# Sharing score banks among edge tiles, and issuing the mixed heads' transfers from GpSimd

### Which function is being tuned?

```python
def _L1_attn_ref(x, W_qkv, b_qkv, W_out, b_out):
    H, Hd = 16, 16                       # x: 1 x 4096 x 256
    slopes = jnp.power(2.0, 8.0*jnp.arange(0, -H, -1, dtype=jnp.float32)/H)
    qkv = x @ W_qkv.T + b_qkv
    ...
    scores = jnp.einsum('bhqd,bhkd->bhqk', q, k)/math.sqrt(Hd)
    rel = jnp.abs(pos[None, :] - pos[:, None])
    probs = jax.nn.softmax(scores - slopes[:, None, None]*rel, axis=-1)
    out = jnp.einsum('bhqk,bhkd->bhqd', probs, v)
    ...
    return out @ W_out.T + b_out
```

### Which lines change?

Where a head reaches n tiles, an edge tile of keys after the core's own queries can meet only some of the four query tiles, the last ones, and an edge tile before them only the first ones. `near_units` gives each such edge tile the range of query tiles within reach and puts two of them, whose ranges do not overlap, into one bank. A unit is now a tuple of one or two pieces. Scores and values of a piece are multiplied over its query tiles alone; the exponential still covers the bank. The transfers of keys and queries of the mixed heads are issued by GpSimd, in its own order and with its own waits, and SyncE keeps those of the even heads and the weight rows.

```diff
+def pieces_of(t, first=0, end=OWN_TILES):
+    return (t, first, end)
+
+def near_units(h):
+    n = sides(h)
+    if OWN_TILES+2*n >= TILES: return [(pieces_of(t),) for t in range(TILES)]
+    after = {t: t-n for t in range(max(n+1, OWN_TILES), OWN_TILES+n)}
+    before = {TILES-d: n-d for d in range(max(n-2, 1), n+1)}
+    cut = []
+    for t, first in after.items():
+        fits = [u for u, last in before.items() if last < first]
+        u = min(fits, key=lambda u: first-before[u])
+        cut.append((pieces_of(t, first, OWN_TILES), pieces_of(u, 0, before.pop(u)+1)))
+    cut += [(pieces_of(u, 0, last+1),) for u, last in before.items()]
+    met = {t for unit in cut for t, _, _ in unit}
+    return [(pieces_of(t),) for t in near_tiles(h) if t not in met]+cut
...
-    rows = [[(h, t) for h in stream for t in near_tiles(h)] for stream in MIXED]
+    rows = [[(h, unit) for h in stream for unit in near_units(h)] for stream in MIXED]
...
         @block.sync
...
-                if piece == 3: load_mixed_keys(FIRST_HEADS[:2], first_mixed_keys_loaded)
-                if piece == 4: load_mixed_keys(FIRST_HEADS[2:], first_mixed_keys_loaded)
-
-                if piece == EVEN_PIECES//2+1:
-                    for s, h in enumerate(FIRST_HEADS): load_queries_of(h, s, 0, first_queries_loaded)
-                if piece == 6: load_mixed_keys(MIXED_HEADS[4:6], late_mixed_keys_loaded)
-                if piece == 7: load_mixed_keys(MIXED_HEADS[6:], late_mixed_keys_loaded)
-
-            sp.wait_ge(scores_ready, groups_of(END_OF_ROUND[EVEN_ROUNDS-1]))
-            for h in LATE_HEADS: load_queries_of(h, SECOND_HEADS.index(h), 1, late_queries_loaded[h])
-
-            sp.wait_ge(scores_ready, groups_of(END_OF_ROUND[LAST_ROUND[EARLY]]))
-            load_queries_of(THIRD, 0, 0, late_queries_loaded[THIRD])
 
         @block.gpsimd
...
+            for n in range(PART_SLOTS): pool.wait_ge(stored[n], 16*stores_of(n, PART_BLOCKS))
+            for piece, heads, loaded in ((2, FIRST_HEADS[:2], first_mixed_keys_loaded), (3, FIRST_HEADS[2:], first_mixed_keys_loaded)):
+
+                pool.wait_ge(scores_ready, groups_of(END_OF_ROUND[piece*PIECE_ROUNDS-1]))
+                load_mixed_keys(heads, loaded)
+
+            pool.wait_ge(scores_ready, groups_of(END_OF_ROUND[TILES-1]))
+            for s, h in enumerate(FIRST_HEADS): load_queries_of(h, s, 0, first_queries_loaded)
+            pool.wait_ge(scores_ready, groups_of(END_OF_ROUND[6*PIECE_ROUNDS-1]))
+            load_mixed_keys(MIXED_HEADS[4:], late_mixed_keys_loaded)
+
+            pool.wait_ge(scores_ready, groups_of(END_OF_ROUND[EVEN_ROUNDS-1]))
+            for h in LATE_HEADS: load_queries_of(h, SECOND_HEADS.index(h), 1, late_queries_loaded[h])
+
+            pool.wait_ge(scores_ready, groups_of(END_OF_ROUND[LAST_ROUND[EARLY]]))
+            load_queries_of(THIRD, 0, 0, late_queries_loaded[THIRD])
...
                     if t >= OWN_TILES:
-                        mm = pe.matmul(out, keys, before, start=True, stop=True)
+                        for t, first, end in pieces:
+                            asked = slice(first*P, end*P)
+                            mm = pe.matmul(out[:, asked], keys if len(pieces) == 1 else mixed_tile(h, t), before[:, asked],
+                                    start=True, stop=True)
...
-                    mm = pe.matmul(out_strips[STRIP*s:STRIP*s+STRIP, SEAT[h][1], :],
-                            head_strip(V_all, t, h), probs[:, unit//3%4, unit%3*BANK:(unit%3+1)*BANK],
-                            start=r == FIRST_ROUND[h], stop=r == LAST_ROUND[h], tile_position=(0, STRIP*s))
+                for turn in range(2):
+                    for s, h, pieces in ROUNDS[r]:
+                        unit = MET.index((r, s, h, pieces))
+                        if turn < len(pieces):
+                            t, first, end = pieces[turn]
+                            mm = pe.matmul(out_strips[STRIP*s:STRIP*s+STRIP, SEAT[h][1], first*P:end*P], head_strip(V_all, t, h),
+                                    probs[:, unit//3%4, unit%3*BANK+first*P:unit%3*BANK+end*P],
+                                    start=r == FIRST_ROUND[h], stop=r == LAST_ROUND[h], tile_position=(0, STRIP*s),
+                                    skip_group_check=True)
```

More of the change, by code:

```diff
@@ L94 @@
 SEAT = {h: (s, n%2) for part in STREAMS for s, stream in enumerate(part) for n, h in enumerate(stream)}
+def pieces_of(t, first=0, end=OWN_TILES):
[13 more added lines that the diff above has]
+    return [(pieces_of(t),) for t in near_tiles(h) if t not in met]+cut
 def rounds_of():
-    even = [[(s, stream[n], t) for s, stream in enumerate(STREAMS[0])] for n in range(2) for t in range(TILES)]
-    rows = [[(h, t) for h in stream for t in near_tiles(h)] for stream in MIXED]
+    even = [[(s, stream[n], (pieces_of(t),)) for s, stream in enumerate(STREAMS[0])] for n in range(2) for t in range(TILES)]
+    rows = [[(h, unit) for h in stream for unit in near_units(h)] for stream in MIXED]
     mixed = [[(s, *row[r]) for s, row in enumerate(rows) if r < len(row)] for r in range(max(map(len, rows)))]
@@ L105 @@
 ROUNDS = rounds_of()
-MET = [(r, s, h, t) for r, row in enumerate(ROUNDS) for s, h, t in row]
+MET = [(r, s, h, unit) for r, row in enumerate(ROUNDS) for s, h, unit in row]
 END_OF_ROUND = list(itertools.accumulate(len(row) for row in ROUNDS))
@@ L2174, in _ @@
             for n in range(PART_SLOTS): sp.wait_ge(stored[n], 16*stores_of(n, PART_BLOCKS))
[L2175 to L2182, removed]
             for piece in range(EVEN_PIECES):
@@ L2210, in _, with load_mixed_keys, load_queries_of, mixed_tile @@
             pool.wait_ge(rows_cleared, 1)
+            def load_mixed_keys(heads, loaded):
+                for h in heads:
+                    at = MIXED_AT[h]
+                    for first, tiles in runs_of(h):
+                        load_head_keys(pool, D, S, h, first, tiles, mixed_keys[:, at*P:(at+tiles)*P], loaded)
+                        at += tiles
+            def load_queries_of(h, s, half, loaded):
+                load_head_queries(pool, D, S, h, query_rows[:, half, :, s, :], slope_diag[:, half, s], loaded)
+            for n in range(PART_SLOTS): pool.wait_ge(stored[n], 16*stores_of(n, PART_BLOCKS))
[10 more added lines that the diff above has]
+            load_queries_of(THIRD, 0, 0, late_queries_loaded[THIRD])
         @block.tensor
         def _(pe):
+            def mixed_tile(h, t):
+                at = (MIXED_AT[h]+near_tiles(h).index(t))*P
+                return mixed_keys[0:ROWS, at:at+P]
             def score_group(n):
@@ L2217, in score_group @@
                 for unit in range(*GROUPS[n]):
-                    r, s, h, t = MET[unit]
+                    r, s, h, pieces = MET[unit]
+                    t = pieces[0][0]
                     half = SEAT[h][1]
+                    before, after = (query_rows[0:ROWS, half, sign, s, :] for sign in range(2))
+                    out = scores[:, n%2, unit%3, :]
                     if r < EVEN_ROUNDS:
@@ L2234, in score_group @@
                             if h not in FIRST_HEADS: pe.wait_ge(late_queries_loaded[h], 16*HALF_LOADS)
[L2235 to L2238, removed]
+                        keys = mixed_tile(h, t)
                     if t >= OWN_TILES:
-                        mm = pe.matmul(out, keys, before, start=True, stop=True)
+                        for t, first, end in pieces:
+                            asked = slice(first*P, end*P)
+                            mm = pe.matmul(out[:, asked], keys if len(pieces) == 1 else mixed_tile(h, t), before[:, asked],
+                                    start=True, stop=True)
                     else:
@@ L2249, in meet_values @@
             def meet_values(r):
-                for s, h, t in ROUNDS[r]:
-                    unit = MET.index((r, s, h, t))
+                for s, h, pieces in ROUNDS[r]:
                     if r == FIRST_ROUND[h]:
```

### What did one profiled run look like?

One profiled execution on the slowest core, in us unless ns is written; L12 is line 12 of the kernel. 1 busy time (PEld: TensorE's weight loads), 2 busy tenths in 40 slices (PEclk: granted clock), 3 DMA queues, 4 the chain that ended last, 5 costly groups with the idle time before them and its releaser, 6 DMA issues. The chain is left out here.

```text
span 1131.1 us, 17186 instructions; the slowest of 8 cores (1122.0 to 1131.1 us)
## 1 busy us (share of the span) xinstructions
PE 1010.5 (89%) x6507; PEld 776.5 (69%) x6507; DVE 587.4 (52%) x1204; ACT 613.9 (54%) x812; POOL 353.0 (31%) x362
## 2 busy tenths in 40 slices
PE   0679999999999999995799999969999998999494
PEld 0568999999999999894599999958732321322363
DVE  4756666666666666424465655379800071130685
ACT  1366555555555555522655445234378787898231
POOL 2455555555555555421221100033400000000140
PEclk9989999999999999987799999968878898999998
DMA  7200000000000030001000000016645534100000
GB/s 213 56 15 11 10 11 11 11 10 10 10 11 10 11 90 3 1 1 26 7 1 2 1 1 1 1 42 167 157 87 132 116 82 94 36 12 1 14 1 20
DMA packets 36816, 42.30 MB, mean 37 GB/s; under 512 B 4715, under 2 KB 31211, under 8 KB 36619
## 3 DMA queue, kind: packets, MB, share of 16 engines
q1 hardware_dynamic: 36731, 41.17, 14.6%
HBM read 33.55 MB, written 7.60 MB: 36 GB/s over the span
## 5 line engine op out<-in xcount | busy, mean ns | idle before, releaser
L2290 ACT ACTIVATE probs<-scores 128x1536 f32<-128x1536 f32 x132 | 186.3, 1450 | 39.2 <-PE scores L2240 28.6
L502 PE MATMUL pf_out<-f_values,f_probs 128*128 128x65 f32 x1536 | 184.5, 274 | 0.0
L502 PEld LDWEIGHTS pf_out<-f_values,f_probs 128*128 128x128 f32 x1536 | 183.2, 194 | 0.0
L546 ACT ACTIVATE f_probs<-pf_scores 128x768 f32<-128x768 f32 (+2 forms) x136 | 105.3, 774 | 132.1 <-PE pf_scores L487 128.2
L383 POOL TENSOR_TENSOR f_probs<-f_probs,seen 128x512 f32<-128x512 f32 x128 | 146.2, 1162 | 36.5 <-ACT f_probs L546 36.2
L2257 PE MATMUL out_strips<-probs,V_all 128*32 128x512 f32 x792 | 114.9, 651 | 0.0
L487 PE MATMUL pf_scores<-queries_high,f_key_parts 128*128 128x384 f32 (+2 forms) x272 | 99.6, 369 | 9.2 <-ACT f_probs L546 6.7
L487 PE MATMUL pf_scores<-queries_low,f_key_parts 128*128 128x384 f32 (+2 forms) x272 | 90.2, 334 | 0.0
L1181 ACT ACTIVATE hidden<-p_h,b 128x512 f32<-128x512 f32 x64 | 44.2, 690 | 76.2 <-PE p_h L1134 74.2
L610 DVE TENSOR_TENSOR f_products<-pf_qk,f_turns 128x512 f32<-128x512 f32 x132 | 84.0, 681 | 2.2 <-PE pf_qk L431 2.1
L1210 DVE TENSOR_TENSOR h_low<-hidden,h_high 128x512 fp32r<-128x512 f32 x64 | 57.3, 897 | 46.3 <-ACT h_high L1184 45.5
(11 more groups left out here) (240 smaller groups left out, 2282.8 us busy)
## 6 DMA issues: line engine op xcount, KB each, us to landing
k_parts<-parts SPq DMA_DIRECT2D x16, 384.0 KB, 4.2
key_rows<-k_parts SPq DMA_DIRECT2D x48, 128.0 KB, 5.5
f_turns<-in_turned SPq DMA_DIRECT2D x34, 128.0 KB, 2.1
X<-in_x SPq DMA_DIRECT2D x8, 512.0 KB, 12.0
ffn_weights<-in_w SPq DMA_DIRECT2D x2, 1024.0 KB, 9.8
query_rows<-q_parts SPq DMA_DIRECT2D x24, 64.0 KB
w_qkv_whole<-in_w_qkv SPq DMA_DIRECT2D x1, 1024.0 KB, 13.7
key_rows<-in_kpos SPq DMA_DIRECT2D x8, 128.0 KB, 3.6
```

Of the source, the lines that this page charges most:

```text
L502: mm = pe.matmul(outs[:, h//4, h%4, :], probs[:, n%4, h, w%3, :], values[:, n%VALUE_SLOTS, h, :], start=b == 0, stop=b == 2, skip_group_ch ...
L546: act.activation(probs[:, n%4, 2*pair:2*pair+2, slots[0]:slots[-1]+1, :].rearrange("p h s q -> p h (s q)"), p_scores[:, :, slots[0]*P:(slo ...
L2290: act.activation(probs[:, n%4, 0:(end-first)*BANK], scores[:, n%2, 0:end-first, :].rearrange("p a b -> p (a b)"), ACT.Exp).then_inc(exps_d ...
```

### How long did it take before?

| what | value |
|---|---|
| median of the timed runs | 1136.03 us |
| the profiled execution's own time | 1134.63 us |
| its span, slowest core (1) | 1131.1 us |
| spans of all cores | 1122.0 to 1131.1 us |
| TensorE busy | 1010.5 us (89%) |
| ScalarE busy | 613.9 us (54%) |
| VectorE busy | 587.4 us (52%) |
| GpSimd busy | 353.0 us (31%) |
| first exponential of the second attention | 820.9 us |
| start of the last one | 1044.5 us |

### Did it help?

Change in run time: -1.6%.

The changed kernel took 1117.7 us (median of 9 runs). Against runs of the kernel before on the same chips the ratio is 0.9837, with an interval of 0.9811 to 0.9864; from 1136.03 us that is 1117.5 us. The profiled execution took 1115.81 us, its slowest core's span is 1113.4 us (1131.1 before). Some executions of either kernel are lengthened by a lower clock on part of the chip; all ratios, and the times of the experiments, leave them out.

A forecast was written before the change was run, and what follows sets the result against it. Where the change acts, TensorE and ScalarE were taken to keep each other busy. The terms summed as 1136 - 10 + 1 - 5 + 7 = 1129 us; the forecast was 1128 us, range 1117 to 1145 us (8 in 10).

The forecast's parts named there:

- the two sources of the gain: Fewer banks in the mixed heads, about 10 us, and no ScalarE wait for keys issued late by SyncE, some 5 us.
- Fewer banks: Exponentials of the mixed heads: 376 score units for 396, 126 groups for 132; about 6.5 groups at 1.53 us, 10 us saved.
- the short products: TensorE, shared banks: two short products of scores and two of values each, over no more columns in total; 1 us charged.
- Keys delayed behind queries on SyncE: Even heads: a key piece issued at 928.78 us behind queries left ScalarE idle 5.05 us; gone with GpSimd, some 5 us saved.
- Head 4's queries late: Mixed round 14: nine transfers, last of 36 on GpSimd, arrive late and TensorE waits; about 7 us lost held likeliest.
- The case for slower: GpSimd issue over 1.3 us delays 68 earlier transfers too; two stalls reach 25 us, about 1147 us; slower by over 0.2%: 0.22.

### Why was the prediction right, and where one term was wrong?

The direction, the range (1117 to 1145 us) and the two sources of the gain held. The terms added up to 1129 us and the forecast was 1128 us, 10 us above the measured 1117.5 us, mostly because one term did not occur. The range held by 0.5 us, and that much was luck: the interval of the ratio reaches from 1114.6 to 1120.6 us, and on another chip the same change measured 0.9731, which from 1136.03 us is 1105.5 us.

In what follows the mixed heads are heads 0 to 6 and 15, computed last; the even heads are 7 to 14, whose keys come in eight pieces, 0 to 7; a group is one exponential over three banks.

- **Main cause of the outcome.** Two savings in the second attention, on the slowest core: the mixed heads took 62.9 us instead of 72.4 (9.5 us, six groups fewer), and the even heads' second half took 49.4 us instead of 56.8 (7.4 us), of which about 7 us were idle time of ScalarE while TensorE waited for a key piece that SyncE had issued late, behind 36 loads of queries. Each was shown alone: with the banks shared and all transfers on SyncE the ratio to the kernel before was 0.9891 (0.982 to 0.9962) and both waits for keys were kept; with only the transfers moved it was 0.9839 (0.9742 to 0.9936), the waits were gone and the 72.4 us stayed.
- **Fewer banks: right, 10 us less 1 us for the short products, measured 9.5.** The prediction took 6.5 groups at 1.53 us. From the first start of the mixed heads to the last there are six groups fewer (20 units are 6.7, but the last group now holds one bank), and from start to start one takes 1.57 us (72.4 us over 46), so two small errors offset each other. The charge for short products was not seen. With the edge tiles cut and each left in a bank of its own the mixed heads took 69.3 us, 3.1 us less than with whole tiles, and the idle time ahead of their exponentials fell from 8.0 to 5.6 us: TensorE had been slowing them. Pairing two in a bank gave 6.4 us more. That is less than the 8.3 us that six groups take back to back (four took 5.60 us, the last of them 1.45, so 1.38 us from start to start), because the same products now stand against fewer exponentials and the idle time rose again, to 7.2 us.
- **Keys delayed behind queries on SyncE: right in kind, 5 us, measured 7 on the slowest core.** I read the first idle gap of 5.05 us and left out the 1.8 us that follows it.
- **A second wait, which the prediction did not see.** Two cores of the kernel before had a granted clock of 1.0 through the stage, where the other six had 0.81 in its first part. They idled 7.6 and 8.9 us before they idled for the key piece of the last bullet, and lost 17 and 19 us to both together. This earlier key piece, piece 5, was not issued late: SyncE had issued it by 885.2 us on one of these cores, and its slowest transfer took 18.3 us to land, behind the keys of head 15. With the mixed heads' transfers on GpSimd, and SyncE issuing the same piece, the slowest took 5.8 to 8.1 us. So the same change measured 0.9837 where the slowest cores had a granted clock of 0.81 and met one wait, and 0.9731 on the chip where all had 1.0.
- **Head 4's queries late, +7 us: the step that failed.** It held likeliest an issue on GpSimd between SyncE's 0.56 us and twice that, so that TensorE would wait for the last of 36 loads. An issue cost 0.61 us: 36 in 21.9 us. The queries were there some 4.6 us before head 4 was scored, and TensorE never waited for them. Without this term the sum was 1122 us.
- **The case for slower (an issue over 1.3 us, 1147 us) did not come about.** GpSimd does stall, on the slowest core 15.79 us while it issues the keys of head 15 and 2.5 to 5.2 us three times later, but it serves nothing that is needed so soon. What a slower issue would have cost was not measured.
- **Was it only the order on SyncE?** Not in the two orders tried. With the 36 query transfers spread over two key pieces on SyncE, the wait for key piece 6 vanished and the one for piece 5, 7.2 to 8.9 us, stayed. With the keys of head 15 moved behind piece 6 as well, that wait vanished too, and 3.6 to 7.6 us were spent waiting for piece 7 instead. Their profiled executions took 1109.5 and 1110.3 us, that of the changed kernel 1102.0 (on the chip of the second). Two orders on one queue are not all orders; a third might do it.

The Trainium skill, page "DMA: Bandwidth & Descriptors", section "Issuing engines are not separate DMA queues", says that issuing from several engines saves only the sequencers' issue time. Issue time was saved here and was not small: six issues took 11.16 us behind large transfers and 3.71 us otherwise. But it was not the only saving, since the keys of piece 5, which SyncE issues in both kernels, also landed sooner after their issue (18.3 us against 6.7 us for the slowest, on the same core). The same page, section "SWDGE vs HWDGE vs iDMA", says that each DMA engine takes the transfers of the software path (GpSimd's) and of the hardware path (SyncE's) from different internal queues in turn. The trace agrees: on a core at clock 1.0 GpSimd stood for 19.25 us until 887.01 us, and the keys that SyncE issued meanwhile, from 879.4 us on, landed within 7.4 us.

### What carries over to other kernels?

Look at what stands in one queue ahead of a transfer with a deadline, in issue time and in bytes, and ask of each wait for data whether the transfer was issued late or landed late: here spreading the queries removed the wait for a late issue, and the wait for a late landing went only when the large load ahead was moved. A burst with slack (here 36 small loads, and the 60 key tiles of heads 6 and 15) did no harm in another queue than the loads that are needed within one stage. Where two engines pace each other, smaller work on the one and fewer instructions on the other both count, so measure a change of tiling in its two halves. Read the waits also on the cores that are not the slowest, since another clock there shows waits that the slowest core hides.

### What did the runs show of the hardware?

- An issue on GpSimd cost 0.61 us here (36 in a row), on SyncE 0.56 us (nine in a row). Around the keys of head 15 both took far longer: six issues of SyncE behind them 11.16 us instead of 3.71, and GpSimd stood 15.79 us between two issues of these keys. While SyncE was held, the DMA engines were not full. In the kernel with the queries spread over two key pieces, core 4, SyncE's six issues ran from 890.14 to 901.29 us; a window within them (the last three numbers are granted clock, DMA share, GB/s):

```profile
897.00:901.00 4.00, 0.00 (x0) 0.00 (x0) 3.86 (x5) 0.00 (x0) 0.00 (x0) 0.86 0.13 52
```

A share of 0.13 is that of two engines out of 16. The Trainium skill, "DMA: Bandwidth & Descriptors", section "Why a DMA increments its semaphore by 16 and not by 1", says that a transfer is spread over the largest number of engines, up to 16, that divides the slowest dimension of both its sides. The keys of a mixed head are loaded in parts of 3, 2 and 1 copies, so this would fit; that a few engines' queues were full while others idled is argued from the share, not shown by a run. Whether GpSimd's queue helped by being separate or by spreading its loads otherwise is open too.
- A wait for keys cost more than itself. With only the banks shared, ScalarE idled 1.81 us again behind 8.62 us of idle time. In the kernel with head 15's keys later, TensorE did nothing from 932 to 936 us (0.00 us busy), and from 936 to 940 us its granted clock was 0.50, the lower level of 1.2 GHz.
